# Causal mask of the score maxima: added by VectorE in the reduction, or written into the banks by TensorE

### Which function is being tuned?

```python
q = einsum('bld,dhk->blhk', xn, Wq)
latent = einsum('bld,dc->blc', xn, Wkv_down)
k, v = einsum('blc,chk->blhk', latent, Wk_up), einsum('blc,chk->blhk', latent, Wv_up)
attn = einsum('bqhd,bkhd->bhqk', q, k) / sqrt(64)
attn = softmax(where(causal, attn, finfo.min))
x = x + einsum('bqhd,hdo->bqo', einsum('bhqk,bkhd->bqhd', attn, v), Wout)
...
x = x + (sum over experts of gelu(xn2 @ w1 + b1) @ w2 + b2) * gate
```

### What does the change do?

The mask becomes one block of 128 by 128. VectorE copies it and the identity to the type that TensorE reads at full rate. Before the scores of a bank, one matmul with the identity as weights writes the block into the diagonal part of every head in the bank (512 columns in bank 0, 256 in banks 1 and 2), and the score matmuls add to it. VectorE then takes the maxima of a whole bank, four or two rows of heads, in one plain reduction. A batch has 12 more matmuls, and 12 reductions in place of 32 masked ones, each of which also had a read of its result.

```diff
-        mask = sb("mask", [P, L])
+        mask = sb("mask", [P, P])
+        mask_r = sb("mask_r", [P, P], F32R)
+        ident_r = sb("ident_r", [P, P], F32R)
...
-                        for j in range(G) if a_ == 0 else range(2 * a_ - 2, 2 * a_):
-                            if a_ == 0:
-                                part, late = bank[:, 0, j * P:j * P + P], mask[:, P:L]
-                            else:
-                                part, late = bank[:, a_, j % 2 * L:j % 2 * L + L], mask[:, :]
-                            ins = dve.tensor_tensor_reduce(part, part, late, 1.0, MASKED, ALU.add, ALU.max,
-                                                           qmax[:, G * t + j, min(a_, 1):min(a_, 1) + 1])
-                        ins.then_inc(max_done, 1)
+                        first, n = (0, G) if a_ == 0 else (2 * a_ - 2, 2)
+                        at = G * t + first
+                        dve.tensor_reduce(qmax[:, at:at + n, min(a_, 1)], bank[:, a_, :].rearrange("p (n k) -> p n k", n=n),
+                                          axis=AX.X, op=ALU.max).then_inc(max_done, 1)
...
+                dve.wait_ge(consts, 2)
+                dve.tensor_copy(ident_r[:, :], ident[:, :])
+                dve.tensor_copy(mask_r[:, :], mask[:, :]).then_inc(rounded, 1)
                 dve.wait_ge(rstd_done, 1)
...
-                dve.wait_ge(consts, 3)
                 for t in range(NG):
                     maxima(0, t)
...
+                        n = G if a_ == 0 else 2
+                        diagonal = bank[:, a_, :].rearrange("p (n k) -> p n k", n=n)[:, :, -P:]
+                        pe.matmul(diagonal, ident_r[:, :], mask_r[:, :].unsqueeze(1).to_broadcast([P, n, P]),
+                                  start=True, stop=False, skip_group_check=True)
                         for j in range(G) if a_ == 0 else range(2 * a_ - 2, 2 * a_):
                             h = G * t + j
                             if a_ == 0:
                                 ins = pe.matmul(bank[:, 0, j * P:j * P + P], Qs[u][0:KS, h, 0:P], Ls[u][0:KS, 0:P],
-                                                start=True, stop=True)
+                                                start=False, stop=True, skip_group_check=True)
                             else:
                                 ins = pe.matmul(bank[:, a_, j % 2 * L:j % 2 * L + L], Qs[u][0:KS, h, P:L], Ls[u][0:KS, :],
-                                                start=True, stop=True)
+                                                start=False, stop=True, skip_group_check=True)
                         ins.then_inc(scores_ready, 1)
```

More of the change, by code:

```diff
@@ L108, in preln_block @@
         consts, zeroed = sem("consts"), sem("zeroed")
-        masks_set, ones_set, selects_begun, shuffles_begun = sem("masks_set"), sem("ones_set"), sem("selects_begun"), sem("shuffles_begun")
+        rounded, masks_set, ones_set, selects_begun, shuffles_begun = sem("rounded"), sem("masks_set"), sem("ones_set"), sem("selects_begun"), sem("shuffles_begun")
         k_zeroed, wT_ready, wT_copied, v_copied = sem("k_zeroed"), sem("wT_ready"), sem("wT_copied"), sem("v_copied")
@@ L294, in _ @@
                 root(0, FIRST, 1)
-                pool.affine_select(out=mask[:, :], in_=mask[:, :], compare_op=ALU.is_ge, fill=MASKED, base=P,
-                                   pattern=[[-1, L]], channel_multiplier=1).then_inc(consts, 1)
+                pool.affine_select(out=mask[:, :], in_=mask[:, :], compare_op=ALU.is_ge, fill=MASKED, base=0,
+                                   pattern=[[-1, P]], channel_multiplier=1).then_inc(consts, 1)
                 W = C // NG
@@ L1012, in _ @@
                 pe.wait_ge(ones_set, 1)
+                pe.wait_ge(rounded, 1)
                 pe.wait_ge(vo_copied, 1)
```

### Where does the old version spend its time?

The page is one execution under the profiler, slowest core; times in us unless marked ns, Lnnn a source line. Parts: engine busy times, 40 slices in busy tenths (PEclk is TensorE's granted clock), DMA queues, the critical chain, the costliest instruction groups (busy, mean ns, idle before and its releaser), DMA issues. The chain is left out here.

```text
span 1072.4 us, 25493 instructions
## 1 busy us (share of the span) xinstructions
PE 969.7 (90%) x7822; PEld 778.6 (73%) x7822; DVE 866.7 (81%) x3530; ACT 673.0 (63%) x1053; POOL 550.2 (51%) x484
## 2 busy tenths in 40 slices
PE   5589898988898888989889888899999999999998
PEld 4467677777676776777777765588888888888886
DVE  4789998889898998988889977777777777777775
ACT  3046464465464554645546545588888888888886
POOL 2148766667476675765666755733334433333340
PEclk9989998999999999999999998999999999999999
DMA  9523423425234243342342520000000000000000
GB/s 275 129 62 83 101 62 86 96 61 118 63 85 96 61 109 72 77 103 62 81 100 63 118 63 3 1 11 11 11 10 10 10 10 10 20 10 10 10 11 20
DMA packets 36755, 64.08 MB, mean 60 GB/s; under 512 B 7780, under 2 KB 22148, under 8 KB 36676
## 3 DMA queue, kind: packets, MB, share of 16 engines
q1 hardware_dynamic: 33460, 62.17, 24.7%
q10 hardware_dynamic: 3216, 1.07, 0.4%
HBM read 7.64 MB, written 4.19 MB: 11 GB/s over the span
## 5 line engine op out<-in xcount | busy, mean ns | idle before, releaser
L564 DVE CUSTOM_DVE_ANT_0 scores_q<-scores_q,mask 128x128 f32<-128x128 f32 x1008 | 323.3, 392 | 3.6 <-PE scores_q L877 2.6
L665 DVE TENSOR_TENSOR Qstack<-probs,Qstack 128x512 fp32r<-128x512 f32 x256 | 178.9, 700 | 88.9 <-ACT probs L504 87.5
L445 ACT ACTIVATE probs<-scores_k 128x1536 f32<-128x1536 f32 x126 | 183.2, 1454 | 71.5 <-PE scores_k L892 70.6
L972 PE MATMUL bank<-Qstack 128*128 128x512 f32 x768 | 217.5, 391 | 3.2 <-DVE Qstack L665 2.9
L320 POOL TENSOR_SCALAR_AFFINE_SELECT probs<-probs 128x512 f32<-128x512 f32 x256 | 176.3, 713 | 60.1 <-ACT probs L445 59.5
L972 PEld LDWEIGHTS bank<-Qstack 128*128 128x128 f32 x768 | 142.7, 188 | 37.6 <-issue 4.9
L502 ACT ACTIVATE Qstack<-scores_q,b_col 128x512 fp32r<-128x512 f32 x192 | 132.5, 690 | 39.9 <-PE scores_q L965 25.1
L435 ACT ACTIVATE O<-bank 128x256 f32<-128x256 f32 x128 | 45.9, 383 | 172.1 <-PE bank L906 168.8
L564 DVE DVE_READ_ACCUMULATOR2_ANT qmax<- 128x1 f32 x1024 | 141.9, 139 | 0.7
L329 POOL TENSOR_TENSOR probs<-probs 128x512 f32<-128x512 f32 x96 | 132.3, 1392 | 2.7
L504 ACT ACTIVATE probs<-scores_q,b_col 128x512 f32<-128x512 f32 x192 | 130.8, 681 | 0.0
(11 more groups left out here) (161 smaller groups left out, 1812.3 us busy)
## 6 DMA issues: line engine op xcount, KB each, us to landing
Qstack<-q_hi SPq DMA_DIRECT2D x256, 128.0 KB, 2.4
Qstack<-q_lo SPq DMA_DIRECT2D x128, 128.0 KB, 2.3
out<-probs SPq DMA_DIRECT2D x16, 256.0 KB, 2.3
w_raw<-in_L_ffn_w SPq DMA_DIRECT2D x1, 1024.0 KB, 10.7
X<-in_L_attn_x_bld SPq DMA_DIRECT2D x1, 768.0 KB, 6.9
probs<-in_L_attn_Wq SPq DMA_DIRECT2D x1, 512.0 KB, 4.6
probs<-in_L_attn_Wout SPq DMA_DIRECT2D x1, 512.0 KB, 8.3
Qstack<-m_hi ACTq DMA_DIRECT2D x32, 16.0 KB, 2.1
```

The lines of the kernel that those rows point to most:

```text
L445: act.activation(Pr[(NG * u + t) % PR][:, 0:PG], bank[:, :, :].rearrange("p a q -> p (a q)"), ACT.Exp).then_inc(exp_done, 1)
L564: ins = dve.tensor_tensor_reduce(part, part, late, 1.0, MASKED, ALU.add, ALU.max, qmax[:, G * t + j, min(a_, 1):min(a_, 1) + 1])
L665: dve.tensor_tensor(h_lo[k % NH], hid[k % NH], h_hi[k % NH].bitcast(F32), ALU.subtract).then_inc(hlo_done, 1)
L972: ins = pe.matmul(sum_banks[u][:, :], ws[:, k, :], hs[k % NH], start=(k == 0 and m == 0), stop=(k == HC - 1 and m == 2))
```

### How fast was the old version?

| what | value |
|---|---|
| measured time, median | 1073.17 us |
| span of the profiled execution | 1072.4 us |
| PE busy | 969.7 us, 90% |
| DVE busy | 866.7 us, 81% |
| ACT busy | 673.0 us, 63% |
| POOL busy | 550.2 us, 51% |
| masked maxima, L564 DVE, x1008 | 323.3 us busy, 392 ns each |
| their read of the result, L564 DVE, x1024 | 141.9 us busy, 139 ns each |
| score matmuls of 128 columns, L877 PE, x504 | 83.5 us busy, 289 ns each |
| score matmuls of 256 columns, L880 PE, x504 | 108.7 us busy, 309 ns each |

### Did it help?

New time over old: 0.9564, so faster.

The kernel after takes 1027.63 us (median; 1026.26 to 1028.23), the kernel before beside it 1073.58 us: a ratio of 0.9564, with a 95% interval of 0.954 to 0.9588. It is about 46 us faster; the prediction was 1064 us with a range from 1044 us.

The account below looks back on a forecast made before the run. TensorE and VectorE, almost equally full, hold each other up; 1.7 us of waits and about half a microsecond of draining against 1.9 us of matmuls gain about 0.25 us a batch, 8 us, plus 2 at first: 1064 us, range 1044 to 1090.

Parts of the forecast that it names:

- The price of the mask matmuls: Attention stage, TensorE: twelve more matmuls a batch, 0.24 us per 512 columns and about 0.12 per 256, cost 1.9 us.
- The pace of VectorE's new maxima: Attention stage, VectorE: a plain 512-column maximum takes 0.67 us, so twelve take 8.0 us a batch in place of 9.9.
- The waits that vanish: Attention stage: TensorE's waits for VectorE at the maxima, together about 1.7 us a batch, should go.
- The draining around the waits: Attention stage, TensorE: draining and refilling around the vanishing waits, half a microsecond or so, is saved as well.
- The length of a batch: Attention stage: a batch takes about 17.8 us (570 over 32), 15.8 of them busy TensorE.
- The start: First batch, where VectorE alone sets the pace: gains about 2 us more.
- The feared way to slower: Attention stage: TensorE already limits, waits only move, half of 1.9 us stays, about 1095 us; slower by over 0.2%: 0.32.

### Why was the prediction wrong?

The direction was right, and so was the view that VectorE's maxima and TensorE hold each other up; the size was not: 10 us were forecast and 46 came. The main cause of the gain is that before the change a loop through both engines set the pace: VectorE's maxima, then TensorE's transpose, weighing and sums, then VectorE's reciprocal of the sums and the next maxima. That loop took 18.94 us a batch with each engine busy for only 17.2 of them. The change took about 1.9 us of busy time off VectorE's part, and the period fell to 18.02 us, where TensorE's own work is the limit: TensorE is then idle for less than 2 of 500 us. The runs take the two halves apart. The mask matmuls alone, added to the kernel before, changed nothing that can be measured (1076.14 us, a ratio of 1.0009 with an interval of 0.9987 to 1.0031). VectorE's shorter part alone, the kernel after without its mask matmuls, took 1012.76 us, 61 us less than before. With both, 46 us are left.

The steps that failed are two terms of the forecast's sum: TensorE's stretches of draining and refilling around its waits were put at half a microsecond a batch, where the runs leave room for about 1.1, and the turn of VectorE's loop, 9.5 us in all, was not in the sum. Point by point:

- **The price of the mask matmuls** (0.24 us for 512 columns, 0.12 for 256, 1.9 us a batch) was right: a bank takes 0.23 us longer with its matmul of 512 columns, and one of 256 holds TensorE for 0.12.
- **The pace of VectorE's new maxima** was a little pessimistic: 0.67 us each was the estimate, and three take 1.82 us, 0.6 each. The maxima of a batch are 2.6 us shorter than before, but VectorE's busy time falls by only 1.9, as its subtractions (1027 to 1257 ns) and normalizations (356 to 527 ns) become slower.
- **The waits that vanish** were right at 1.7 us a batch (18.94 less 17.22 busy), and they do vanish.
- **The draining around the waits was mis-sized, and so the pace of a batch.** The prediction gave it half a microsecond. TensorE's other work in a batch is 18.0 - 1.9 = 16.1 us once nothing interrupts it, and the profile before called 17.2 us busy, so about 1.1 us of what is called busy is put down to stretches in which the pipeline runs out before a wait and fills after it. With it the sum is 1.7 + 1.1 - 1.9 = 0.9 us a batch in place of 0.25; over 28 periods that is 26 us of the gain in place of 8. The 1.1 us are worked out as what makes the sum come out, so its agreement with the measured 0.93 us does not test it. Parts of it can be seen. Before the change the 16 matmuls of the projection are called busy for 1.95 us in front of a wait, and after it, with no wait behind them, the next matmul starts 1.79 us after the first (264.21 and 266.00 us); the twelve query matmuls hold TensorE for 1.8 us before (256.69 to 258.74 us, less a wait of 0.23) and for 1.42 after (256.97 to 258.39). The kernel without the mask matmuls, with the same 194 matmuls in a batch but fewer waits than the kernel before, is busy for 16.75 us and points the same way; and the mask matmuls added alone raised TensorE's busy time by 1.24 us and not by 1.9. The rest of the 1.1 us was not taken apart.
- **The length of a batch** was too small as well. The prediction divided 570 us by 32 batches, but the 31 periods between the first and the last reciprocal are already 605.5 us; so its 17.8 us for a period and 15.8 for TensorE in it stand for 18.94 and 17.22. That its 17.7 us for a busy TensorE after the change lies near the measured 18.02 is luck: from 17.22 it would have come to 19.1.
- **The turn of the loop was not in the sum at all.** At every third batch VectorE stood 2.7 to 3.1 us before the reciprocal with nothing to wait for but issue, and that batch took about 1.4 us longer. Seven such periods were 9.5 us. After the change they are gone. With 52 idle increments of a semaphore a batch put back on VectorE the turn took 19.55 us again, the instruction queue moved 56 packets as before in place of 17, and the kernel took 1042.45 us: about 15 us of the gain hang on the number of VectorE's instructions, some 11 of them at the turns. The Trainium skill (Runtime: NRT & Kernel Launch, section Instruction fetch mechanics) says that a taken branch to a page that is not held forces a fetch before the engine goes on; the trace agrees with the idle time at the turn and with the packets. The view of waits of the kernel before shows it, idle time of the reciprocal that ended in issue, 20.1 us in 7 places; the sum left it out.
- **The start** was put at 2 us. The first reciprocal comes 5.9 us sooner, and the end of the stage and what follows give 4.0 us more. The first batch's maxima take 7.3 us in place of 10.2, which is 3 of the 5.9; the rest of both was not taken apart, and the lower clock in the trace before (0.96 against 1.00 up to the first reciprocal) may have a part in it.
- **The feared way to slower**, in which TensorE is already the limit, did not hold before the change; it holds after. Without the mask matmuls the new kernel takes 1012.76 us, so they now cost 15 us. They do not cost the full 1.9 us a batch, since VectorE's loop then sets 17.55 us: its subtractions of the rounded queries slow down from 1027 to 1503 ns and its normalizations from 356 to 717 ns. In that kernel the first of the two subtractions starts at 272.53 us while GpSimd's product of 271.48 to 273.87 us runs. The Trainium skill (SBUF — State Buffer, section Who interferes with whom) says that a VectorE instruction with two SBUF inputs contends with a GpSimd instruction that reads SBUF, and that a plain reduction does not; the trace fits, as the reductions stay at 672 to 679 ns in the kernel after and in this one, but no run took GpSimd's work away. The normalizations have only one such tensor as input, so what slows them stays open.

With 32 plain maxima by head in place of the 12 over whole banks the kernel takes 1031.2 us. So it is the mask, added by VectorE, and the separate read of each result that cost the time; the larger instructions add some 4 us.

### What carries over to other kernels?

When two engines are each 90% full and wait for each other, look for the loop that closes through both, and take the period from one instruction that comes once a batch: its distance gives the pace, and what stands in front of it names the limit. In this kernel, work moved from one side of such a loop to the other was nearly free as long as it fell where the other side waited, and the gain ended where that side was full. Idle time that ends in "issue" at the turn of a loop belongs in the sum; here fewer instructions in the loop's body took it away.

### What did the hardware show that was not expected?

- At the turn of a loop of three batches VectorE stood for 2.3 to 3.1 us with the longer program, and with the shorter one no such idle time is left; increments of an unused semaphore were enough to bring it back.
- VectorE's subtraction of 128 x 512 elements took 1027 ns before, 1257 ns after, and 1503 ns without the mask matmuls, with nothing changed in it but when it runs; the reductions from PSUM did not move (672 to 679 ns after and without the mask matmuls).
- TensorE's busy time is not its work alone: the same 194 matmuls of a batch show 17.22 us in the kernel before and 16.75 us in the kernel without the mask matmuls, which waits less.
